# Four cross-attention layers: two of four context pieces issued on ScalarE's queue

## What was changed

Pieces 1 and 3 of `first` (the second and the fourth) are issued by ScalarE behind its two small transfers; pieces 0 and 2 stay the first two of SyncE's queue. Tiles, semaphores, waits and the order of every consumer stay as they are.

```diff
--- before.py
+++ after.py
@@ -355,7 +355,7 @@
                 sp.dma_start(wo[:, i % 2], io["wo"][i]).then_inc(sems[f"dma_wo{i % 2}"], 16)
 
             first_quarter = QW
-            for c in range(CTC):
+            for c in range(0, CTC, 2):
                 sp.dma_start(first[:, c], io["ctxT_wk"][c]).then_inc(sems[f"dma_ctx{c}"], 16)
             sp.dma_start(x_wq[:, 0, :, 0:S + first_quarter], io["xT_wq"]).then_inc(sems["dma_x_wq"], 16)
             sp.dma_start(wv_raw[0][:], io["wv"][0]).then_inc(sems["dma_wv0"], 16)
@@ -700,6 +700,8 @@
 
             act.dma_start(tok_i[:], io["tokens"]).then_inc(sems["dma_masks"], 16)
             act.dma_start(masks[:], io["masks"]).then_inc(sems["dma_masks"], 16)
+            for c in range(1, CTC, 2):
+                act.dma_start(first[:, c], io["ctxT_wk"][c]).then_inc(sems[f"dma_ctx{c}"], 16)
             for step in ORDER:
                 kind = step[0]
                 if kind == "exp":
```

## The computation

```python
q = heads(x @ Wq); k = heads(context @ Wk); v = heads(context @ Wv)
logits = einsum("bhqd,bhkd->bhqk", q, k) * scale + col_bias
out = einsum("bhqk,bhkd->bhqd", softmax(logits), v)
x = merge(out) @ Wo + bo + x
```

## Baseline

| | |
|---|---|
| time, median of 2 runs | 211.5 us (210.88 to 212.12) |
| the profiled execution | 211.25 us, span of the slowest core 209.5 us |
| spans of the 8 cores | 206.8 to 209.5 us |
| mean granted TensorE clock | 0.984 to 0.995 |
| busy share of the span: PE, ACT, DVE, POOL | 96%, 65%, 63%, 54% |
| chain that ended last | PE 94%, DVE 2%, DMA 2% |
| DMA | 22.19 MB, mean 106 GB/s |

### Profiler output for the unedited kernel

One profiled execution on the slowest core, in us unless ns is written; L12 is line 12 of the kernel. 1 busy time (PEld: TensorE's weight loads), 2 busy tenths in 40 slices (PEclk: granted clock), 3 DMA queues, 4 the chain that ended last, 5 costly groups with the idle time before them and its releaser, 6 DMA issues.

```text
span 209.5 us, 4178 instructions; the slowest of 8 cores (206.8 to 209.5 us)
## 1 busy us (share of the span) xinstructions
PE 201.1 (96%) x1445; PEld 184.8 (88%) x1445; DVE 131.0 (63%) x421; ACT 136.4 (65%) x342; POOL 112.8 (54%) x174
## 2 busy tenths in 40 slices
PE   1999999999999999999999998999999999999994
PEld 0579999999999999999989987999898998899792
DVE  0656534466555343467889764588788647988871
ACT  3259755746867633487767597476897845787770
POOL 2019868464899993954867449500345335353460
PEclk9999888999999999999999999999999999999999
DMA  5998604309175349270319400350000000000000
GB/s 120 261 331 266 208 6 178 128 0 296 16 273 185 164 114 365 80 293 3 102 27 280 198 3 0 100 203 0 0 5 2 0 0 3 0 2 5 0 0 22
DMA packets 8260, 22.19 MB, mean 106 GB/s; under 512 B 848, under 2 KB 3776, under 8 KB 7856
## 3 DMA queue, kind: packets, MB, share of 16 engines
q1 hardware_dynamic: 8016, 21.89, 32.4%
q10 hardware_dynamic: 224, 0.04, 0.2%
HBM read 21.82 MB, written 0.11 MB: 105 GB/s over the span
## 4 chain that ended last, share of the span: by engine, by line
PE 94%; DVE 2%; DMA 2%; ACT 0%; issue 0%
PE bank L408 49%; PE bank L537 10%; PE bank L527 7%; PE bank L568 7%; PE bank L593 6%; PE bank L461 5%; PE bank L416 4%; PE bank L555 3%; DMA first<-in_ctxT_wk 2%; PE bank L518 1%; PE bank L430 1%; PE bank L486 1%; DVE xn L846 0%; DVE pT L751 0%; DVE x_after L836 0%
## 5 line engine op out<-in xcount | busy, mean ns | idle before, releaser
L925 POOL TENSOR_TENSOR wv_lo<-wv_raw,wv_hi 128x256 fp32r<-128x256 f32 (+1 forms) x46 | 33.8, 765 | 26.2 <-ACT wv_hi L617 26.1
L660 ACT ACTIVATE probs<-probs,neg_max 112x375 f32<-112x375 f32 x64 | 38.2, 600 | 13.1 <-DVE neg_max L794 13.1
L408 PE MATMUL bank<-wv_hi,ctxT_hi 128*125 128x256 f32 (+1 forms) x140 | 42.2, 301 | 0.0
L408 PE MATMUL bank<-wv_hi,ctxT_lo 128*125 128x256 f32 (+1 forms) x140 | 39.9, 285 | 0.0
L408 PE MATMUL bank<-wv_lo,ctxT_hi 128*125 128x256 f32 (+1 forms) x140 | 39.9, 285 | 0.0
L925 POOL TENSOR_TENSOR wk_lo<-wk_raw,wk_hi 128x256 fp32r<-128x256 f32 (+1 forms) x45 | 32.2, 747 | 11.6 <-ACT wk_hi L617 11.5
L950 POOL TENSOR_TENSOR probs<-probs,row_inv 112x375 f32<-112x375 f32 x24 | 19.4, 818 | 31.8 <-DVE row_inv L800 31.7
L751 DVE TENSOR_TENSOR pT<-bank,pT 125x336 fp32r<-125x336 f32 x64 | 28.9, 500 | 6.5 <-ACT pT L617 6.0
L408 PE MATMUL bank<-ctxT_hi,wk_hi 128*128 128x376 f32 x92 | 32.2, 350 | 0.0
L408 PE MATMUL bank<-ctxT_lo,wk_hi 128*128 128x376 f32 x92 | 31.0, 337 | 0.0
L408 PE MATMUL bank<-ctxT_hi,wk_lo 128*128 128x376 f32 x92 | 30.9, 336 | 0.0
(11 more groups left out here) (95 smaller groups left out, 379.2 us busy)
## 6 DMA issues: line engine op xcount, KB each, us to landing
wv_raw<-in_wv SPq DMA_DIRECT2D x11, 512.0 KB, 4.7
wk_raw<-in_wk SPq DMA_DIRECT2D x11, 512.0 KB, 5.3
wo<-in_wo SPq DMA_DIRECT2D x3, 1024.0 KB, 7.0
x_wq<-in_wq SPq DMA_DIRECT2D x2, 1024.0 KB, 8.9
first<-in_ctxT_wk SPq DMA_DIRECT2D x4, 316.0 KB, 5.9
x_wq<-in_wq SPq DMA_DIRECT2D x1, 768.0 KB, 12.6
wv_raw<-in_wv_wide SPq DMA_DIRECT2D x1, 640.0 KB, 5.2
rows_in<-in_rows SPq DMA_DIRECT2D x1, 560.0 KB, 7.3
```

The source lines that it names most:

```text
L408: last = nc.tensor.matmul(dst, lhs(a, c), rhs(b, c), start=(i == 0), stop=(i == total - 1))
L660: nc.scalar.activation(probs[:, n % HELD, e, :], probs[:, n % HELD, e, :], ACT.Exp, bias=neg_max[:, n % HELD, e:e + 1], scale=-1.0, accum_ ...
L925: return nc.gpsimd.tensor_tensor(dst, raw, hi.bitcast(F32), ALU.subtract)
```

## Expected

TensorE, busy 96% of the span, was taken to bound the kernel, so a start delay comes out nearly whole. +2.1 us less 0.6 for slack and clock gave 211.5 + 1.5 = 213.0 us, range 211.3 to 214.8.

## Measured

Change in run time: +0.78%.

| | before | after |
|---|---|---|
| time, median | 211.5 us (210.88 to 212.47, 12 runs) | 213.25 us (212.5 to 214.7, 13 runs) |
| ratio after to before | | 1.0078, 95% interval 1.0055 to 1.0101 |
| profiled execution, span of its slowest core | 211.25, 209.5 us | 213.28, 211.3 us |
| second piece there, mean of the 8 cores | 6.4 us | 8.3 us |
| last float32 product ends, mean of the 8 cores | 11.8 us | 14.8 us |

The kernel became 0.78% slower, 1.75 us. The landing of a piece is read here, as in the earlier trace rows, from the start of ScalarE's copy of it (`ctxT_hi`), which waits for nothing else; the means are over the profiled execution's eight cores. Medians are taken over all runs, while a ratio leaves out those in which cores were slowed at a lower granted clock, so the two can differ a little.

A forecast was written before the change was run, and what follows sets the result against it.

The forecast's parts named there:

- at most 0.6 us to be won: At the start, TensorE idles 0.61 us for the second piece; the change can save at most about that, only through this piece.
- the queues share the DMA engines: On ScalarE's queue, the second piece shares the DMA engines with the third piece and the x_wq transfer.
- two reasons: Second piece moves mostly after the masks land (until 6.8 us), then shares engines with third piece and x_wq, taking about 2.2 us.
- 8.9 us: Forecast landing of the second piece, in place of 6.77 us.
- 2.1 us at the start: The twelve products behind the second piece start 2.1 us later, as that piece lands late.
- the twelve records behind the second piece: TensorE's twelve products after the second piece, which took 6.0 us before (6.79 to 12.77), start 2.1 us later.
- The discount of 0.6 us: Taken off the 2.1 us delay at the start, for slack and clock variation.
- The sum of +1.5 us: Whole kernel: 2.1 us later at the start less 0.6 us, added to 211.5 for 213.0 us.
- near 11 us and in time: The fourth context piece should land near 11 us, still in time for TensorE's products.
- ScalarE's two added issues: Issuing the two moved pieces costs ScalarE under 1 us before 4.3 us, where it only waits.

## Review

### Why the prediction was right, and which of its reasons were not

**The cause of the slowdown.** The change cost 1.75 us (213.25 against 211.5, ratio 1.0078) because it put the second context piece behind the third in the order of issue, while TensorE takes the pieces in order. The third is issued by SyncE at about 1.2 us, the second by ScalarE at 1.65, behind its two small issues. The second landed 1.9 us later on the mean of the cores (8.3 us, not 6.4) and the third took its old place. Two kernels show that this is the cause. With one queue for all pieces, and only the third issued ahead of the second, the kernel took 1.0102 (1.0066 to 1.0137) of the time before. With two queues, but the second piece issued ahead of the third, it took 1.0021 (0.9987 to 1.0056), no difference that can be measured.

**Two queues moved nothing faster.** The prediction saw at most 0.6 us to be won, TensorE's idle time for the second piece, and held that the queues share the DMA engines. That was right, though the 0.61 us is idle time between weight loads, and 0.29 us pass between them there anyway, so that only about 0.3 us of it was a wait. Issued at the same moment as the first, on the other queue, the second piece landed with it on seven of eight cores, at about 6.1 us, and the first was 2 us late. The Trainium skill, DMA: Bandwidth & Descriptors, "Issuing engines are not separate DMA queues", says that transfers started by different engines run on the same 16 DMA engines and interleave, and that only issue time is saved. The traces agree: on the slowest core after, the engines were busy for 0.89 of the stretch from 8.0 to 9.7 us, and for 0.95 of it on that of the kernel before, so the second queue found them hardly idle.

**The step that failed: why the second piece is late.** The prediction gave two reasons, that it stands behind the masks in ScalarE's queue, and that it then shares the engines with the third piece and the x_wq transfer (x and the first query weights). It got 8.9 us from them; the profiled slowest core showed 8.86, and the mean was 8.3. The masks and x_wq were not the reason when tried. With x_wq and all that follows held back until the second piece had landed, it landed at the same 8.3 us. With tokens and masks taken out of its queue and the piece issued at 1.5 us, it landed at 8.0, still behind the third. What is left of the two reasons is the third piece: it takes the place ahead, and that is enough. So it was partly luck that 8.9 us came near. The Trainium skill, DMA: Bandwidth & Descriptors, "Queues, rings and completion order", has each DMA engine alternate between its queues. Alone, that would have let the second piece land near the third in the kernel with the small transfers moved away; the third had come at about 6.2 us there, 1.8 us ahead (from the mean landing times of SyncE's two pieces), though the two were issued 0.3 us apart. What gives the earlier issue so much isn't shown. Nor is it why, with the second piece alone moved and the fourth issued on SyncE's queue at the same moment, the second came only at 10.0 us.

**The term that was mis-sized: 2.1 us at the start.** The products end 3.0 us later on the mean of the cores (14.8, not 11.8), more than the 1.9 us of the landing. The prediction let the twelve records behind the second piece take 6.0 us as before; they took 7.07 on the slowest core. Weight loads of these records are 0.63 us apart at first and about half of that later. The first of these lines is from the slowest core before, where six loads take 1.94 us from 10.23; the others are from that after, where the wide spacing lasts to 14.68:

```profile
10.23 1.94 PEld L416 LDWEIGHTS bank<-first 128*128 128x128 f32 x6 [0.29 <-issue]
```

```profile
13.43 0.34 PEld L416 LDWEIGHTS bank<-first 128*128 128x128 f32 x1 [0.29 <-issue]
14.05 0.34 PEld L416 LDWEIGHTS bank<-first 128*128 128x128 f32 x1 [0.29 <-issue]
14.68 0.66 PEld L416 LDWEIGHTS bank<-first 128*128 128x128 f32 x2 [0.29 <-issue]
```

The later pace began between about 7 and 10.3 us on the cores before, and between 9.2 and 14.7 us on those after. With the idle time ahead of the second piece filled by useless products, TensorE went on at 0.34 us for each record right from the landing, and the products ended 0.9 us sooner on the mean (13.9), though the fourth piece then held it up by 0.9 to 2.0 us on five cores. So the wait costs twice at this place, once as time and once as pace. The granted clock stands at 1.00 in this stretch of both kernels, so the profile's column of it doesn't show the step; the ratio of the paces is that of TensorE's two levels, 1.2 and 2.4 GHz. The Trainium skill, TensorE: Matmul & The Clock Gate, "What's actually happening", has the slow level as the default, which activity releases; the trace agrees as to the order.

**The discount of 0.6 us.** It stood in for slack and the clock. Less than the 3.0 us at the end of the products did come out: 2.3 us in the mean core span (210.4 against 208.1) and 1.75 us in the time. The sum of +1.5 us was near because a start taken too small (2.1 for 3.0) and a discount taken too small (0.6 for about 1.3) offset each other; that is luck too. The granted clock moved in favour of the kernel after. One core, before and then after, in the stretch from 22.4 to 40 us (columns: busy times of PE, PEld, DVE, ACT, POOL with counts, then granted clock, DMA share, GB/s):

```profile
22.40:40.00 17.60, 17.60 (x122) 17.18 (x122) 8.57 (x27) 11.48 (x27) 10.90 (x17) 0.85 0.36 123
```

```profile
22.40:40.00 17.60, 17.60 (x136) 17.20 (x135) 8.44 (x27) 12.26 (x30) 13.55 (x20) 1.00 0.51 133
```

In the same 17.6 us TensorE did 136 records in place of 122. In this stretch all eight cores were granted 0.85 to 0.97 before; after, six were granted 1.00 and two 0.84. But the clock was not changed by itself, and the delay shrank without it as well. On two other chips, in runs where every core was granted 0.997 or more, of the kernel before too, three kernels whose products ended 2.3, 3.0 and 2.1 us later than at 11.8 us (two pieces swapped in one queue; later transfers held back; small transfers moved away) had mean core spans only 1.5, 2.4 and 1.7 us longer. So neither the clock's share of the 1.3 us nor that of slack is shown.

**What the prediction didn't see: a second wait.** SyncE holds the third unit's value weights until TensorE has used the first. On one core those went out at 19.1 us in place of 16.0, and the output weights of the first layer, behind them, at 34.3 in place of 30.6. The same core after, TensorE's wait between 38 and 60 us (in total, times, longest):

```profile
PE bank L593 <- DMA wo<-in_wo: 1.0, 1, 1.0
```

Four of eight cores wait 0.3 to 1.0 us there (0.8, 1.0, 0.4, 0.3); the same core before has no wait for a transfer in that stretch. The output weights are part of the chain's 10% of DMA (4% of the span). That the late start brings this wait isn't shown: with two pieces swapped in one queue the output weights went out at up to 34.2 us, and no core waited for them.

**Smaller steps.** The fourth piece was forecast near 11 us and in time; it came at 11.9 on the mean, and TensorE waited for it on two cores (0.4 and 0.7 us). With the fourth piece alone moved, the products ended 0.7 us later, and the time changed by nothing that could be resolved, 1.0024 (0.9965 to 1.0082). ScalarE's two added issues pushed its table load from 1.65 to 2.61 us, and it ended at 3.89, before the first piece was there: free, as forecast.

### What to carry to other kernels

Before spreading transfers over two queues, write down the moment at which each is issued and the order in which its consumer takes them; the piece needed next has to be the one issued next, over all queues together. A queue whose first entries are something else starts late by their issue time (here 0.45 us each), and that was enough to lose a place that is worth 1.9 us. A wait of TensorE in its first microseconds can cost more than its length (here the products ended 3.0 us later for a piece that came 1.9 us later), so look at the spacing of the weight loads behind it as well.

### What the runs showed of the hardware

- A lead of 0.3 to 0.45 us in the issue decided the order in which the second and the third piece, 316 KB each, landed, by 1.2 to 1.8 us, across two queues; issued at the same moment, first and second piece landed together on seven of eight cores, at about 6.1 us.
- Moved alone, the second piece landed at 10.0 us, about 3.5 us behind the third (by the median landing time of SyncE's three pieces), though issued only 0.45 us after it, with the fourth issued on the other queue at the same moment. With x_wq there in place of the fourth it landed at 8.3 us.
- With a gap of up to 1.9 us in TensorE's first work, its step to the faster pace (weight loads 0.31 to 0.34 us apart in place of 0.63) came between 9.2 and 14.7 us, where it came between about 7 and 10.3 before. With the gap filled, the faster pace was there on every core when the second piece came (8.3 to 9.6 us), also on the one core where TensorE still waited 1.65 us for it.
